# Cross-attention scores of 256 keys in two banks, with the zero score of the end key kept apart

### Which function is being tuned?

```python
q_r = jnp.einsum('bshq,hqr->bhsr', q_big, W_qr)
k_r = jnp.einsum('bld,hdr->bhlr', kv_rope, W_kr)
scores = jnp.einsum('bhsr,bhlr->bhsl', q_r, k_r)
attn = jax.nn.softmax(scores, axis=-1)
ctx_c = jnp.einsum('bhsl,bld->bhsd', attn, kv_rope)
ctx_lat = jnp.einsum('bhsd,hkd->bhsk', ctx_c, w_kc_kv)
```

### Which lines change?

The turned keys, the scores and the weights lose the 257th column. The four tiles of 256 scores lie in banks 0 and 1, two to a bank, and one reduction of VectorE takes all four maxima; a further small VectorE instruction takes the minimum of the negated maximum and zero, which stands for the end key. ScalarE takes one more exponential, of the negated maximum itself (the end key's term), and VectorE adds it to the sums ahead of the reciprocal. The scores of a batch wait for both exponentials of their bank. The turned weights move from banks 4 and 5 to banks 2 and 3, and TensorE's wait on the latents at the second step of a turn is dropped. GpSimd's block, which zeroed the 257th column, is gone.

```diff
@@ -680,11 +680,12 @@
         half = sb(st, "half", [LC, NC, DC])
         end = sb(st, "end_all", [P, 2, DC])
         end_t = sb(st, "end_t", [P, CH, B])
-        kr_t = sb(st, "kr_t", [P, 2, CH, L])
+        kr_t = sb(st, "kr_t", [P, 2, CH, NC * LC])
         nmax = sb(st, "nmax", [P, 2, HQ])
         esum = sb(st, "esum", [P, 2, HQ])
+        enull = sb(st, "enull", [P, 2, HQ])
         rsum = sb(st, "rsum", [P, 2, HQ])
-        at = sb(st, "at", [P, 2, HQ, L])
+        at = sb(st, "at", [P, 2, HQ, NC * LC])
         at_t = sb(st, "at_t", [LC, NC, H * S])
         cx = sb(st, "cx", [P, CH, H, P])
         lat = cx[:, 0, :, :]
@@ -709,7 +710,7 @@
         turned_out = sig("turned_out")
         scored = sig("scored")
         max_ready = sig("max_ready")
-        exp_done = sig("exp_done", ahead=4)
+        exp_done = sig("exp_done", ahead=5)
         rsum_ready = sig("rsum_ready")
         normed = sig("normed")
         at_turned = sig("at_turned")
@@ -727,6 +728,8 @@
         dve_order = es.enter_context(nc.semaphore("p2_dve_order"))
 
         LF = H // 4
+        HE = HQ + 1
+        scores = psum[:, 0:2, :].rearrange("p n (s l) -> p (n s) l", s=2)
 
         ROUNDING = ((0, 1, 2), (3,), (4,), (5, 6, 7))
         AROUND = ((0,), (1,), (), (2, 3))
@@ -805,16 +808,11 @@
                     sp.wait_ge(w_in[v].sem, w_in[v].at(TURNS + 1))
                     sp.wait_ge(kv_in[v].sem, kv_in[v].at(B // 2 + 2))
 
-            @block.gpsimd
-            def _(pool):
-                pool.sem_inc(roped.sem, roped.ahead - 1)
-
-                pool.memset(kr_t[:, :, :, L - 1:L], 0.0).then_inc(roped.sem, 1)
-
             @block.vector
             def _(dve):
                 order = Order(dve_order)
                 w_free.open(dve)
+                roped.open(dve)
 
                 def rope(b, u, loads, first=False):
 
@@ -887,18 +885,23 @@
                 rope(0, 0, 1, True)
                 rope(1, 1, 1, True)
                 reduce(0, 1)
-                base, per = order.so_far(), U * (4 + 3 + 4 + 1 + 2 + 1)
+                base, per = order.so_far(), U * (4 + 3 + 4 + 1 + 2 + 1 + 2)
                 with dve.Fori(0, TURNS) as turn:
                     order.start(base + turn * per)
                     for u in range(U):
                         b, v = U * turn + u, u % 2
-                        for t in range(0, HQ, 2):
-                            dve.wait_ge(scored.sem, scored.at(HQ * b + t + 2))
-                            dve.tensor_reduce(out=nmax[:, v, t:t + 2], in_=psum[:, t:t + 2, 0:L],
-                                              axis=AX.X, op=ALU.max, negate=True)\
-                                .then_inc(max_ready.sem, 1)
+                        dve.wait_ge(scored.sem, scored.at(HQ * (b + 1)))
+                        dve.tensor_reduce(out=nmax[:, v, :], in_=scores, axis=AX.X, op=ALU.max,
+                                          negate=True).then_inc(order.sem, order.one())
+                        dve.wait_ge(order.sem, order.so_far())
+
+                        dve.tensor_scalar(out=nmax[:, v, :], in0=nmax[:, v, :], scalar1=0.0,
+                                          scalar2=None, op0=ALU.min).then_inc(max_ready.sem, 1)
                         rope(b + 2, (u + 2) % U, U // 2 * turn + u // 2 + 2)
-                        dve.wait_ge(exp_done.sem, exp_done.at(HQ * (b + 1)))
+                        dve.wait_ge(exp_done.sem, exp_done.at(HE * (b + 1)))
+                        dve.tensor_tensor(out=esum[:, v, :], in0=esum[:, v, :], in1=enull[:, v, :],
+                                          op=ALU.add).then_inc(order.sem, order.one())
+                        dve.wait_ge(order.sem, order.so_far())
                         dve.reciprocal(rsum[:, v, :], esum[:, v, :]).then_inc(rsum_ready.sem, 1)
 
                         for part in ROUNDING[u]:
@@ -933,19 +936,19 @@
 
             def exponentials(act, b, u):
                 v = u % 2
+                act.wait_ge(max_ready.sem, max_ready.at(b + 1))
+                act.activation(enull[:, v, :], nmax[:, v, :], ACT.Exp).then_inc(exp_done.sem, 1)
                 for t in range(HQ):
-                    if t % 2 == 0:
-                        act.wait_ge(max_ready.sem, max_ready.at(HQ // 2 * b + t // 2 + 1))
-                    act.activation(at[:, v, t, :], banks[t][:, 0:L], ACT.Exp,
+                    act.activation(at[:, v, t, :], scores[:, t, :], ACT.Exp,
                                    bias=nmax[:, v, t:t + 1], accum_out=esum[:, v, t:t + 1])\
                         .then_inc(exp_done.sem, 1)
 
             def divide(act, b, u):
 
                 act.wait_ge(rsum_ready.sem, rsum_ready.at(b + 1))
-                act.wait_ge(exp_done.sem, exp_done.at(HQ * (b + 1)))
+                act.wait_ge(exp_done.sem, exp_done.at(HE * (b + 1)))
                 for t in range(HQ):
-                    ins = act.activation(at[:, u % 2, t, 0:NC * LC], at[:, u % 2, t, 0:NC * LC], ACT.Copy,
+                    ins = act.activation(at[:, u % 2, t, :], at[:, u % 2, t, :], ACT.Copy,
                                          scale=rsum[:, u % 2, t:t + 1])
                 ins.then_inc(normed.sem, 1)
 
@@ -956,7 +959,7 @@
                     if cc == 0:
 
                         act.wait_ge(mixed.sem, mixed.at(CH * b))
-                    act.activation(at_t[:, cc, :], banks[4 + cc % 2], ACT.Copy).then_inc(at_out.sem, 1)
+                    act.activation(at_t[:, cc, :], banks[2 + cc % 2], ACT.Copy).then_inc(at_out.sem, 1)
 
             def mixed_context(act, b, u, turn):
 
@@ -1050,9 +1053,9 @@
                 pe.wait_ge(turned_out.sem, turned_out.at(CH * (b + 1)))
                 for t in range(HQ):
 
-                    pe.wait_ge(exp_done.sem, exp_done.at(HQ * (b - 1) + t + 1))
+                    pe.wait_ge(exp_done.sem, exp_done.at(HE * (b - 1) + t // 2 * 2 + 3))
                     for cc in range(CH):
-                        ins = pe.matmul(banks[t][:, 0:L], qs[:, u, cc, t * P:(t + 1) * P],
+                        ins = pe.matmul(scores[:, t, :], qs[:, u, cc, t * P:(t + 1) * P],
                                         kr_t[:, u % 2, cc, :], start=cc == 0, stop=cc == CH - 1)
                     ins.then_inc(scored.sem, 1)
 
@@ -1063,7 +1066,7 @@
 
                     pe.wait_ge(at_out.sem, at_out.at(NC * b + cc - 1))
                     for t in range(HQ):
-                        ins = pe.transpose(banks[4 + cc % 2][:, t * P:(t + 1) * P],
+                        ins = pe.transpose(banks[2 + cc % 2][:, t * P:(t + 1) * P],
                                            at[:, u % 2, t, cc * LC:(cc + 1) * LC], ident[:, :])
                     ins.then_inc(at_turned.sem, 1)
                 pe.wait_ge(at_out.sem, at_out.at(NC * (b + 1)))
@@ -1109,9 +1112,6 @@
                             pe.wait_ge(qc_out.sem, qc_out.at(H * (turn + 1)))
                         score(pe, b, u)
                         turn_kr(pe, b + 1, u + 1)
-                        if u == 1 and not first:
-
-                            pe.wait_ge(lat_out.sem, lat_out.at(LF * turn))
                         if not (first and u == 0):
                             mix(pe, b - 1, (u - 1) % U, b + 2)
                             if u == 0:
@@ -1119,6 +1119,7 @@
                         if u == U - 1:
 
                             pe.wait_ge(mixed_out.sem, mixed_out.at(CH * b))
+                            pe.wait_ge(lat_out.sem, lat_out.at(LF * turn))
                             fold_queries(pe, turn + 1)
 
                 steps(0, True)
```

### What does the profiler show before the change?

One profiled execution on the slowest core, in us unless ns is written; L12 is line 12 of the kernel. 1 busy time (PEld: TensorE's weight loads), 2 busy tenths in 40 slices (PEclk: granted clock), 3 DMA queues, 4 the chain that ended last, 5 costly groups with the idle time before them and its releaser, 6 DMA issues. The chain is left out here.

```text
span 1826.8 us, 25292 instructions
## 1 busy us (share of the span) xinstructions
PE 1447.9 (79%) x6792; PEld 874.1 (48%) x6792; DVE 1340.6 (73%) x2522; ACT 697.1 (38%) x1353; POOL 144.0 (8%) x167
## 2 busy tenths in 40 slices
PE   3999931677878877885999993877665299999999
PEld 3994411465665556563444441444344144444554
DVE  5888887899999999993388884457775578887111
ACT  3113421556666756762032332444344133333100
POOL 0000000000000000000113222000000033333000
PEclk9559975889998999897999996889887599999999
DMA  5889973553654465356354626000010254130111
GB/s 182 303 277 318 336 250 117 190 186 97 209 188 164 148 215 185 105 203 242 122 195 150 225 95 232 24 30 29 29 57 29 107 193 165 66 114 0 46 57 57
DMA packets 118420, 271.09 MB, mean 148 GB/s; under 512 B 11184, under 2 KB 40272, under 8 KB 115696
## 3 DMA queue, kind: packets, MB, share of 16 engines
q1 hardware_dynamic: 94192, 196.18, 31.1%
q10 hardware_dynamic: 24192, 74.46, 11.3%
HBM read 203.26 MB, written 60.85 MB: 145 GB/s over the span
## 5 line engine op out<-in xcount | busy, mean ns | idle before, releaser
L1362 PE MATMUL psum<-big,lat 128*128 128x512 f32 x512 | 223.7, 598 | 16.4 <-DMA lat<-latent_d 16.4
L2049 PE MATMUL psum<-gu,x 128*128 128x512 bf16 x1024 | 223.3, 382 | 12.2 <-DMA gu<-gate_up_q 9.9
L1074 PE MATMUL psum<-at_t,kr 128*128 128x512 f32 x256 | 137.8, 689 | 41.6 <-ACT at_t L959 41.6
L2049 PEld LDWEIGHTS psum<-gu,x 128*128 x1024 | 100.7, 98 | 134.6 <-issue 15.5
L1362 PEld LDWEIGHTS psum<-big,lat 128*128 128x128 f32 x512 | 97.8, 192 | 137.1 <-issue 137.1
L1055 PE MATMUL psum<-kr_t,qs 128*128 128x257 f32 x512 | 117.7, 382 | 9.2 <-ACT qs L919 5.0
L1739 PE MATMUL psum<-big,xq_t 128*128 128x512 bf16 x384 | 101.8, 426 | 27.2 <-DVE x L1688 21.6
L1224 POOL TENSOR_TENSOR xn<-hn,gains 128x1024 f32<-128x1024 f32 x24 | 59.2, 2496 | 745.5 <-DVE hn L1341 745.5
L651 PE MATMUL psum<-big 128*128 128x512 f32 x256 | 113.1, 605 | 0.8 <-ACT big L573 0.8
L2077 PE MATMUL psum<-down,mt 128*128 128x512 bf16 x512 | 111.1, 379 | 0.2
L1055 PEld LDWEIGHTS psum<-kr_t,qs 128*128 128x128 f32 x512 | 95.5, 190 | 33.0 <-issue 15.2
(11 more groups left out here) (185 smaller groups left out, 2734.9 us busy)
## 6 DMA issues: line engine op xcount, KB each, us to landing
w<-in_gate_up SPq DMA_DIRECT2D x18, 1024.0 KB, 5.6
w<-in_down SPq DMA_DIRECT2D x34, 512.0 KB, 5.2
rows<-in_bit_w ACTq DMA_DIRECT2D x32, 512.0 KB, 7.5
big<-in_gate_up SPq DMA_DIRECT2D x16, 1024.0 KB, 8.9
gate_up_q<-q SPq DMA_DIRECT2D x32, 512.0 KB, 3.4
raw<-in_bit_w ACTq DMA_DIRECT2D x32, 512.0 KB, 5.1
gu<-gate_up_q SPq DMA_DIRECT2D x16, 1024.0 KB, 6.4
kv<-in_ctx SPq DMA_DIRECT2D x36, 256.0 KB, 3.3
```

The lines of the kernel that those rows point to most:

```text
L1074: ins = pe.matmul(banks[6 + cc][:, :], kr[:, u, j, cc * P:(cc + 1) * P], at_t[:, j, :], start=j == 0, stop=j == NC - 1)
L1362: ins = pe.matmul(banks[2 * u + hf], lat[:, u, h, :], wo[:, h, hf * 512:(hf + 1) * 512], start=h == 0, stop=h == H - 1)
L2049: ins = pe.matmul(banks[2 * s + half], x3[:, t, c, :], gu[:, v, half:2 * PPC:2, c * P:(c + 1) * P], start=c == 0, stop=c == JL - 1)
```

### How long did it take before?

| what | before |
|---|---|
| time, median of 3 runs | 1824.75 us (1824.27 to 1824.98) |
| time of the profiled execution | 1828.86 us |
| its span | 1826.8 us |
| TensorE (PE) busy, of the span | 1447.9 us (79%) |
| VectorE (DVE) busy | 1340.6 us (73%) |
| ScalarE (ACT) busy | 697.1 us (38%) |
| GpSimd (POOL) busy | 144.0 us (8%) |
| score matmuls (L1055), first and last start | 320.9 us and 812.6 us |

### Did it help?

Change in run time: +0.79%.

The changed kernel takes 1838.99 us, median of 4 runs (1836.96 to 1839.93), against 1824.51 us (1822.93 to 1824.98, 4 runs) for the kernel before: slower by 14.5 us, a ratio of 1.0079 with a 95% interval of 1.0062 to 1.0097. The profiled execution took 1839.93 us, its span is 1838.0 us.

The account below looks back on a forecast made before the run. The prediction took VectorE to pace the cross-attention: 0.30 us more a step, 9.6 us in 32 steps, less 1.5 us swallowed by waits, gives +8 us. It forecast 1833 us, range 1828 to 1839.

Parts of the forecast that it names:

- VectorE sets the pace: Cross-attention: in a 60 us stretch VectorE is busy 56.46 us, TensorE 47.95, ScalarE 38.98, so VectorE's 32 steps price the change.
- One reduction for two saves nearly nothing: VectorE's maxima: the pair holds it 1.20 us, one reduction of 1024 elements takes 1.21 us, so nearly nothing is saved.
- The minimum adds 0.11 us a step, the addition 0.19 us: VectorE's two added small instructions: about 0.11 and 0.19 us, 0.30 us a step, 9.6 us in 32 steps.
- One step in four swallows its addition, 1.5 us back: About one VectorE step in four waits 1.1 us for exchanged maxima, which swallows its addition: 1.5 us back.
- The later exponentials may make VectorE wait: ScalarE's exponentials start about 0.3 to 0.8 us later, with one more ahead; VectorE may wait a little in a few steps.
- The way to be not slower: Small instructions vanish in VectorE's waits, reduction saves 0.08 us a step: 1822 us; chances: faster 0.07, within 0.2% 0.13.

Follow-up runs that it names:

- the four other kernels that were tried: Changed kernel without the addition, 1828.13 us; without minimum and addition, 1822.32; with two maxima, 1838.30; kernel before with two small instructions added, 1836.87.

### Why was the prediction right in its direction and short in its size?

The kernel became slower because two instructions on four numbers a row, a minimum behind the maxima and an addition ahead of the reciprocal, were added to each of the 32 steps of VectorE, the engine that paces the cross-attention. With both taken out of the changed kernel (which leaves the end key out of the softmax), and its new banks, its single reduction and its extra exponential left in, the time was 1822.32 us, a ratio of 0.9979 (0.9963 to 0.9994) to the kernel before; with a minimum and an instruction of the addition's size put into the kernel before, it was 1836.87 us against 1825.65 us on the same chip.

The loss is 14.5 us where the prediction's sum had 8. The measured 1838.99 us lies at the very top of the range, 1828 to 1839 us; the path and the direction were right by the argument, that the time still fell inside was luck.

**VectorE sets the pace: right.** It is busy 56.47 us of a 60 us stretch after the change, 56.46 before, and with a minimum and an instruction of the addition's size put into the kernel before, its cross-attention grew by 13.7 us, where the change made it grow by 14.2. TensorE's narrower matmuls (379 ns as before), the freed banks and the wait on the latents, which the diff moves from a turn's second step to its last, brought nothing that could be seen: without the two small instructions the cross-attention took 540.1 us against 540.4.

**One reduction for two saves nearly nothing: right.** A reduction of 1024 elements takes 1217 ns, two of 514 take 685 ns each and overlap to 1.20 us of VectorE's time. What there was to save lay in the overlap with the instruction behind, 1.13 us against 1.20, and the minimum took that away.

**The minimum adds 0.11 us a step, the addition 0.19 us: too low, and this is the step that was short.** From the maxima to the start of the rope it is 1.35 us in the second and fourth step of a turn (1.20 before), and 1.45 to 1.46 us in the other two, where the minimum holds VectorE for 0.20 to 0.21 us and not for 0.10. The trace also records VectorE's register instructions, which make the values for the rope's semaphore waits: two in those two steps, one in the others. In the kernel before they ran ahead of the rope by 0.4 us or more, during earlier work. In the changed kernel they begin 0.01 us behind the start of the minimum, which waits for the reduction's result, and the rope starts 0.04 us behind the end of the last of them, in all 32 steps; the same holds in every trace with the minimum. No run took them out.

With 0.01 us more at the rope's first multiply that is 0.16 to 0.27 us instead of 0.11. The addition's own 0.19 us was right, but the reciprocal behind it holds VectorE 0.10 us instead of 0.09, and the instruction after that 0.03 us longer (it lasts 2.29 us instead of 2.26): 0.24 us together.

So a step has 0.40 to 0.51 us more, where the prediction had 0.30. The prediction took an instruction's own duration and one gap; what it left out is that an instruction which waits for its neighbour's result also takes away their overlap (the reduction holds VectorE 1.25 us ahead of the minimum, and 1.13 us where the minimum is gone), and holds back the register instructions that had run ahead. A further 1.2 us is a wait ahead of the maxima of the weight blocks in the first step of each turn: they start 0.46 us after the instruction in front of them instead of 0.34 (0.75 once). Its cause stays open.

**One step in four swallows its addition, 1.5 us back: right.** VectorE's waits for the exchanged maxima fell from 12.1 to 10.6 us, and the fourth step of a turn, which has such a wait, grew by 0.16 us, where the second grew by 0.40. Up to the last maxima the stage grew by 12.1 us where the prediction's sum had 8.

**The later exponentials may make VectorE wait: they don't.** They end 0.59 us before the addition in the step where they ended 0.75 us before the reciprocal, and VectorE's waits for ScalarE went from 1.7 us to none listed.

**The end of the stage was left out of the sum.** From the start of the last maxima to the output projection it takes 49.7 us instead of 47.6. VectorE paces only the first part of that: ScalarE's next conversion waits for the weights that VectorE quantizes, and ScalarE's first copy of folded queries starts 831.64 - 823.12 = 8.52 us after the maxima instead of 821.82 - 813.70 = 8.12, which is the step's own 0.40 us. From there to the division of the last weights it is 837.65 - 831.64 = 6.01 us instead of 826.45 - 821.82 = 4.63. There ScalarE copies the folded queries, before without a pause, after with waits for TensorE's fold. Of the fold's 64 matmuls the first 16 and the other 48 in the timeline, in the kernel before:

```profile
819.97 1.26 PE L1034 MATMUL psum<-qg,wkr 64*128 64x128 f32 x16 [1.06 <-ACT cx L968]
822.24 3.90 PE L1034 MATMUL psum<-qg,wkr 64*128 64x128 f32 x48 [1.00 <-ACT qs L919]
```

and in the changed kernel:

```profile
827.98 1.29 PE L1037 MATMUL psum<-qg,wkr 64*128 64x128 f32 x16 [1.85 <-ACT cx L971]
832.06 5.24 PE L1037 MATMUL psum<-qg,wkr 64*128 64x128 f32 x48 [2.78 <-ACT qs L922]
```

Windows of about this fold (length, busy PE, PEld, DVE, ACT, POOL, granted clock, DMA share, GB/s), before:

```profile
820.00:827.00 7.00, 5.14 (x64) 4.75 (x64) 5.28 (x12) 7.00 (x19) 0.00 (x0) 1.00 0.39 122
```

and after:

```profile
828.00:837.60 9.60, 6.51 (x64) 6.13 (x64) 8.08 (x14) 6.67 (x17) 0.00 (x0) 0.64 0.37 116
```

The same 64 matmuls were busy 5.14 us at the full 2.4 GHz and 6.51 us at a granted clock of 0.64, that is for the most part at 1.2 GHz, after TensorE had stood idle 1.9 us ahead of the fold and 2.8 us within it (1.1 and 1.0 us before). The rest of the stage's end adds 0.35 us, nearly all of it from the store of the last latents to the projection. In the four other kernels that were tried the piece from the copy to the division takes 5.7 to 6.5 us as well, the 48 matmuls 5.0 to 5.8 us at a granted clock of 0.50 to 0.68, even without the two small instructions. So about 1 us of the longer end goes with something that all five share or is chance in the one trace of the kernel before, whose own folds took from 6.2 to 10.2 us in other turns. This stays open.

**The way to be not slower** was that the small instructions vanish in waits and only the reduction's saving shows, 1822 us. They did not vanish; with both taken out the kernel took 1822.32 us.

### What carries over to other kernels?

On the engine that sets the pace, a small dependent instruction is paid by the time from the start of its predecessor to the start of its successor, not by its own duration: here 0.15 to 0.17 us of instruction became 0.16 to 0.27 us of step. Where it waits for a result of its own engine, look also at the register instructions behind it, which wait with it. Fewer elements or fewer large instructions gain nothing if they are bought with small ones in a chain on that engine; a column that carries a constant through work that is done anyway (here a 257th key, which cost TensorE nothing that the trace shows) can be the cheaper way. And where an engine paces a loop, look at the stage's end by itself: here other engines paced most of it.

### What did the runs show of the hardware that was not expected?

A VectorE reduction of 1217 ns let an independent multiply start 1.13 us after its own start, and a minimum that needs its result, behind a semaphore wait, only after 1.25 us: 0.12 us more. The kernel before has such a pair with instructions of equal length:

```profile
625.53 0.69 DVE L835 TENSOR_TENSOR kr<-kr,half 128x512 f32<-128x512 f32 x1
626.26 0.69 DVE L838 TENSOR_TENSOR kr<-kr,end_all 128x512 f32<-128x512 f32 x1
626.87 0.17 DVE L902 RECIPROCAL rsum<-esum 128x4 f32<-128x4 f32 x1
```

The first holds VectorE 0.73 us, with a dependent behind it, and the second 0.61 us, with the independent reciprocal behind it: 0.12 us again. The Trainium skill, in "VectorE: DVE Perf Modes", section "The DRAIN you can't avoid", tells of a chain of eight copies in which a semaphore after each cost nothing extra against one after the last, and adds that an instruction that is not held starts earlier. No run here has such a chain; in the two pairs measured here the wait on the result did cost 0.12 us, and the independent instruction did start earlier.

Register instructions of VectorE that stand behind an instruction which waits for a result wait too: behind the minimum they began 0.01 us after its start, in all 128 steps of the four traces that have it, and where two of them stood and not one the rope started 0.10 to 0.11 us later.

Four elements a row from SBUF take VectorE 0.155 to 0.178 us, and 1024 take 1.212 us from SBUF (the reduction at L233 of the kernel before) and 1.217 us from PSUM. The Trainium skill, in "VectorE: DVE Perf Modes", section "The TRN2 errata — SBUF-src ops pay a fixed extra latency per instruction", says that instructions that read SBUF pay an extra cost that is fixed for each instruction, so that many small ones pay it each time; this case's trace agrees, with these numbers.
